# Local attention: sines' table in PSUM, no unread products in the rotations, batch 0's first scores ahead of the last unit's turning

## What was changed

- The sines' table is copied by ScalarE once per stage from SBUF into PSUM (bank 3 of batch 1), and VectorE's product reads it there. Both batches' q now turn through bank 3 of batch 0 (TQ), so a turning also waits for the copies of the unit before it.
- The FILL products are gone.
- scores(0, 0) is issued between the turnings of units 6 and 7; ScalarE does exps(0, f, 0) behind the copies of unit 6, ahead of those of unit 7.
- VectorE forms rotB of unit 0 ahead of the sums of squares of unit 1. In stage 7 the v projection of unit 0 goes ahead of the q, k projection of unit 1. The definitions of scores and exps move up.

```diff
--- before.py
+++ after.py
@@ -216,6 +216,9 @@
         Vn = [t[:, :].rearrange("p (t h d) -> p t h d", t=NT, h=LH) for t in big]
 
 
+        tabS_psum = bank[1][3].rearrange("p (t a d) -> p t a d", t=NT, a=2)
+        TQ = bank[0][3]
+
         Vs = [t[:, :].rearrange("p (t h d) -> p t h d", t=NT, h=LH) for t in big2]
         qrT = [t[:, :].rearrange("p (a s) -> p a s", a=NPAIR) for t in qbuf]
 
@@ -305,6 +308,7 @@
 
         kept_ready = sem("kept_ready")
         tab_ready = sem("tab_ready")
+        tab_psum = sem("tab_psum")
         qkv_psum = pair("qkv_psum")
         sq_sb = pair("sq_sb")
         ss_ready = pair("ss_ready")
@@ -335,7 +339,6 @@
 
         v, sc, te, gp = nc.vector, nc.scalar, nc.tensor, nc.gpsimd
         XC = {0: 0, 4: 1, 6: 2}
-        FILL = 3
 
         sS_x = [t[:, :, :].rearrange("p a c -> p (a c)") for t in sS]
         PT = [[prT[b][:, n * S:(n + 1) * S] for n in range(4)] + [sS_x[b][:, n * S:(n + 1) * S] for n in range(3)]
@@ -1668,46 +1671,6 @@
                                     W["lLqkv"][:, l, j * LHD:(j + 1) * LHD], start=True, stop=True)
                 ins.then_inc(v_psum[b] if 2 in which else qkv_psum[b], 1)
 
-            for u in range(2):
-                if u and k == 7:
-                    turn_normed(pe, k, 1, X[1])
-                pe.wait_ge(yT_sb[u], YT_AT.index(k) + 1)
-                project(u, (0, 1))
-            for u in range(2):
-                project(u, (2,))
-            pe.wait_ge(qn_ready[0], NT * l + 1)
...
-                if u in (B * NT - 3, B * NT - 2):
-
-                    for _ in range(FILL):
-                        te.matmul(bank[b][0 if u + 2 == B * NT else 3][:, :], ones_sq[:, :], W["lLqkv"][:, l, 0:LHD],
-                                  start=True, stop=True)
-
             def scores(t, b):
 
 
@@ -1716,7 +1679,8 @@
                     pe.wait_ge(p_sb[b], XS + 2 * n)
                 else:
                     pe.wait_ge(loc_ready, 1)
-                    pe.wait_ge(qkT_sb[b], NT * (l + 1))
+                    pe.wait_ge(qn_ready[b], NT * (l + 1))
+                    pe.wait_ge(qkT_sb[b], NT * l + 1)
                 for w in range(2):
                     for f in range(2):
 
@@ -1734,6 +1698,47 @@
                                             stop=c == FH - 1)
                             if c == FH - 1 and w:
                                 ins.then_inc(s_psum[b], 1)
+
+            for u in range(2):
+                if u and k == 7:
+                    turn_normed(pe, k, 1, X[1])
+                    project(0, (2,))
+                pe.wait_ge(yT_sb[u], YT_AT.index(k) + 1)
+                project(u, (0, 1))
+            if k != 7:
+                project(0, (2,))
+            project(1, (2,))
+            pe.wait_ge(qn_ready[0], NT * l + 1)
+            project(2, (0, 1))
+            for u in range(B * NT):
+                t, b = divmod(u, B)
+                n = NT * l + t
+                pe.wait_ge(rot_ready[b], 2 * n + 1)
+                pe.wait_ge(rotB_ready[b], n + 1)
+                if t:
+                    pe.wait_ge(qkT_sb[b], n)
+                if u:
+                    pe.wait_ge(qkT_sb[1 - b], NT * l + (u - 1) // B + 1)
+                pe.wait_ge(v_sb[b], n + 1)
+
+                for part in (rotA, rotB):
+                    for c in range(NPAIR):
+                        te.matmul(TQ[:, c * P:(c + 1) * P], part[b][:, 0, 2 * c:2 * c + 2, :], ident[:, :],
+                                  start=(part is rotA and c == 0), stop=(part is rotB and c == NPAIR - 1))
+                pe.wait_ge(kr_ready[b], n + 1)
+                for c in range(NPAIR):
+                    ins = te.transpose(bank[b][2][:, c * P:(c + 1) * P], rotA[b][:, 1, 2 * c:2 * c + 2, :],
+                                       ident[:, :])
+                ins.then_inc(qkT_psum[b], 1)
+                if u + 3 < B * NT:
+                    t1, b1 = divmod(u + 1, B)
+                    pe.wait_ge(qn_ready[b1], NT * l + t1 + 1)
+                    project(u + 3, (0, 1))
+                if u + 2 < B * NT:
+                    pe.wait_ge(qkT_sb[b], n + 1)
+                    project(u + 2, (2,))
+                if u == B * NT - 2:
+                    scores(0, 0)
 
             def finish_tile(t, b, part):
                 n = NT * l + t
@@ -1778,8 +1783,7 @@
                                         v_of[b][:, t, 2 * c + f, :], start=True, stop=True)
                 ins.then_inc(o_psum[b], 1)
 
-            for b in range(B):
-                scores(0, b)
+            scores(0, 1)
             for t in range(NT):
                 for b in range(B):
                     turn(t, 0, b)
@@ -1832,6 +1836,14 @@
                 act.wait_ge(ss_ready[b], NT * l + t + 1)
                 sc.activation(ssc[b][:, :, :], ss[b][:, :, :], ACT.Sqrt).then_inc(norm_sb[b], 1)
 
+            def exps(t, f, b):
+                act.wait_ge(sub_sb[b], 2 * (NT * l + t) + f + 1)
+                for c in range(FH):
+                    at = f * FH + c
+                    ins = sc.activation(Pn[b][f][:, c * P:(c + 1) * P], bank[b][f][:, c * P:(c + 1) * P], ACT.Exp,
+                                        bias=mx[b][:, at:at + 1])
+                ins.then_inc(p_sb[b], 1)
+
             turned(0)
 
             sc.activation(table[:, :], zeros[:, :], ACT.Sqrt)
@@ -1842,6 +1854,9 @@
                 turned(1)
                 squares(0)
             norms(0)
+            act.wait_ge(tab_ready, l + 1)
+            act.wait_ge(yT_sb[1], YT_AT.index(k) + 1)
+            sc.activation(tabS_psum, tabS, ACT.Copy).then_inc(tab_psum, 1)
             squares(1)
             norms(1)
             for u in range(2):
@@ -1851,13 +1866,16 @@
                 t, b = divmod(u, B)
                 n = NT * l + t
                 act.wait_ge(qkT_psum[b], n + 1)
-                sc.activation(qrT[b][:, :, t * P:(t + 1) * P], bank[b][3][:, :].rearrange("p (c q) -> p c q", c=NPAIR),
+                sc.activation(qrT[b][:, :, t * P:(t + 1) * P], TQ.rearrange("p (c q) -> p c q", c=NPAIR),
                               ACT.Copy)
                 sc.activation(krT[b][:, :, WIN + t * P:WIN + (t + 1) * P],
                               bank[b][2][:, :].rearrange("p (c q) -> p c q", c=NPAIR), ACT.Copy)\
                     .then_inc(qkT_sb[b], 1)
                 if u + 2 < B * NT:
                     norms(u + 2)
+                if u + 2 == B * NT:
+                    for f in range(2):
+                        exps(0, f, 0)
                 if u + 3 == B * NT:
 
                     sc.activation(table[:, :], zeros[:, :], ACT.Exp)
@@ -1865,14 +1883,6 @@
                     squares(u + 3)
                 if u + 2 < B * NT:
                     values(u + 2)
-
-            def exps(t, f, b):
...
 
             def turned_copy(t, f, b):
                 m = 2 * (NT * l + t) + f
@@ -1885,9 +1895,8 @@
                 act.wait_ge(oT_psum[b], NT * l + t + 1)
                 sc.activation(oT[b][:, :], bank[b][2][:, :], ACT.Copy).then_inc(oT_sb[b], 1)
 
-            for b in range(B):
-                for f in range(2):
-                    exps(0, f, b)
+            for f in range(2):
+                exps(0, f, 1)
             for t in range(NT):
                 for f in range(2):
                     for b in range(B):
@@ -1932,8 +1941,7 @@
 
             square_sums(0)
             normalise(0)
-            square_sums(1)
-            dve.wait_ge(tab_ready, l + 1)
+            dve.wait_ge(tab_psum, l + 1)
             for u in range(B * NT):
                 t, b = divmod(u, B)
                 n = NT * l + t
@@ -1943,9 +1951,11 @@
                 for h in range(2):
                     ins = v.tensor_tensor(rotB[b][:, :, :, h * H2:(h + 1) * H2],
                                           qn[b][:, :, :, (1 - h) * H2:(2 - h) * H2],
-                                          tabS[:, t, :, h * H2:(h + 1) * H2].rearrange("p a (u d) -> p a u d", u=1)
+                                          tabS_psum[:, t, :, h * H2:(h + 1) * H2].rearrange("p a (u d) -> p a u d", u=1)
                                           .to_broadcast([P, 2, LH, H2]), ALU.mult)
                 ins.then_inc(rotB_ready[b], 1)
+                if u == 0:
+                    square_sums(1)
                 if u + 1 < B * NT:
                     normalise(u + 1)
                 if u + 2 < B * NT:
```

## What the kernel has to compute

```python
h = shift_token(x); qkv = h @ wqkv                 # 128 -> 3 x 512, 8 heads of 64
q = l2norm(q) * qs;  k = l2norm(k) * ksc
q = q * cos * scale + rotate_half(q) * sin * scale
k = k * cos / scale + rotate_half(k) * sin / scale
# windows of 64 queries, each sees its own window and the one before
sim = einsum('bhwid,bhwjd->bhwij', bq * 8, bk);  sim = where(mask, -max, sim)
attn = softmax(sim);  o = einsum('bhwij,bhwjd->bhwid', attn, bv)
x = x + o @ wo
# then layer norm, a gated feed-forward layer, and x + ...
```

## Baseline

| | before |
|---|---|
| time, median of 3 (lowest to highest) | 590.37 us (589.95 to 591.42) |
| profiled execution: its time, its span | 588.28 us, 586.5 us |
| busy: PE, DVE, ACT, POOL | 521.4, 384.5, 261.7, 130.3 us |
| products that nobody reads, L1708 | 24 passes, 592 ns each |
| window 380 to 390 us: PE, DVE, ACT, POOL busy | 7.04, 2.58, 6.29, 3.65 us, granted clock 0.96 |
| window 390 to 430 us: PE, DVE, ACT busy | 35.55, 18.21, 24.80 us, granted clock 0.97 |

### Its profile

How to read it: one execution, slowest core, us unless ns; L and a number is a source line. 1 busy time by engine, 2 the same in 40 slices (tenths; PEclk the granted TensorE clock), 3 DMA queues, 4 the chain that set the end, 5 groups by cost and what they waited for, 6 DMA issues and landing times. The chain is left out here.

```text
span 586.5 us, 9743 instructions
## 1 busy us (share of the span) xinstructions
PE 521.4 (89%) x3848; PEld 340.4 (58%) x3849; DVE 384.5 (66%) x889; ACT 261.7 (45%) x574; POOL 130.3 (22%) x153
## 2 busy tenths in 40 slices
PE   4899879967899999999989799978899799988897
PEld 3555357635455466666664456567765366667754
DVE  5877986998766845544695699735453599544452
ACT  2165665423265322222245455456742544466641
POOL 4731113100200000000150177810010287500010
PEclk9999798778999999999999999989999999989999
DMA  8500000000000000000420000500000000500000
GB/s 303 201 2 1 1 2 0 0 1 1 1 1 2 0 1 2 0 1 0 181 89 1 0 1 1 129 1 2 2 2 0 0 2 17 113 1 3 2 1 36
DMA packets 6087, 16.14 MB, mean 28 GB/s; under 512 B 2144, under 2 KB 3177, under 8 KB 5274
## 3 DMA queue, kind: packets, MB, share of 16 engines
q1 hardware_dynamic: 6042, 15.52, 8.4%
HBM read 11.27 MB, written 0.52 MB: 20 GB/s over the span
## 5 line engine op out<-in xcount | busy, mean ns | idle before, releaser
L393 POOL TENSOR_TENSOR rstd<-veps,neg_half 128x4 f32<-128x4 f32 x20 | 21.2, 1060 | 331.7 <-DVE veps L359 331.7
L1633 POOL TENSOR_TENSOR rotAbuf<-qnbuf,wdT_buf 128x512 f32<-128x512 f32 x32 | 47.7, 1512 | 40.6 <-issue 29.2
L1667 PE MATMUL bank<-late_buf,yT 128*128 128x512 f32 x96 | 44.7, 600 | 7.4 <-ACT yT L1806 4.4
L1521 ACT ACTIVATE big<-bank,w_mb 128x512 f32<-128x512 f32 x32 | 22.0, 687 | 59.5 <-PE bank L1461 59.5
L1581 DVE SCALAR_TENSOR_TENSOR big<-bank,w_mb,big 128x512 f32<-128x512 f32 x32 | 24.0, 750 | 31.4 <-ACT big L1521 31.4
L1944 DVE TENSOR_TENSOR rotBbuf<-qnbuf,wtmp 128x512 f32<-128x512 f32 x32 | 39.2, 1264 | 0.1
L1873 ACT ACTIVATE prT<-bank,mx 128x128 f32<-128x128 f32 x128 | 34.5, 394 | 9.7 <-DVE mx L1960 9.7
L770 DVE TENSOR_REDUCE qnbuf<-bank 128x8 f32<-128x616 f32 (+1 forms) x36 | 35.4, 1011 | 3.8 <-PE bank L563 3.0
L1960 DVE TENSOR_REDUCE mx<-bank 128x4 f32<-128x512 f32 x32 | 20.6, 686 | 22.9 <-PE bank L1732 22.8
L1498 PEld LDWEIGHTS bank<-late_buf,big 128*128 128x128 f32 x256 | 30.6, 192 | 6.6 <-issue 6.5
L1460 PE MATMUL bank<-yT,late_buf 128*128 128x512 f32 x64 | 33.1, 599 | 0.0
(11 more groups left out here) (306 smaller groups left out, 1151.0 us busy)
## 6 DMA issues: line engine op xcount, KB each, us to landing
late_buf<-in_mL SPq DMA_DIRECT2D x3, 1024.0 KB
big<-big SPq DMA_DIRECT2D x4, 520.0 KB, 5.7
big<-big SPq DMA_DIRECT2D x4, 390.0 KB, 3.8
late_buf<-in_lLqkv SPq DMA_DIRECT2D x1, 1536.0 KB, 6.5
w_keys<-in_keys SPq DMA_DIRECT2D x1, 979.5 KB
w_query<-in_query SPq DMA_DIRECT2D x1, 768.0 KB, 6.9
late_buf<-in_lLw SPq DMA_DIRECT2D x1, 682.0 KB, 8.6
X<-in_x SPq DMA_DIRECT2D x2, 256.0 KB, 5.0
```

The costliest lines, as they stand in the source:

```text
L1633: gp.tensor_tensor(rotA[b][:, a, :, :], qn[b][:, a, :, :], tabC[:, t, a:a + 1, :].to_broadcast([P, LH, LD]), ALU.mult)\
L1667: ins = te.matmul(bank[b][j][:, :], yT[b][:, t * P:(t + 1) * P], W["lLqkv"][:, l, j * LHD:(j + 1) * LHD], start=True, stop=True)
```

## Forecast, written ahead of the run

VectorE was taken to bound a unit's preparation, with TensorE the limit after the change. Per stage 2 us from the units and 6 us from the preparation's end, over two stages 16 us: 590.4 to about 574.5 us, range 571 to 581.

## Timing with the edit

Run time went down by 3.3%.

The changed kernel takes 569.9 us (median of 4 runs, 569.73 to 574.15; the three besides the highest within 0.3 us) against 590.46 us (4 runs, 589.95 to 591.42): ratio 0.9667, 95% interval 0.9621 to 0.9714. The profiled execution took 570.01 us with a span of 568.2 us, 18.3 us less span than before.

The account below looks back on a forecast made before the run.

Parts of the forecast that it names:

- VectorE limits a unit, the table in PSUM frees it, TensorE limits it next, for 2 us a stage: Preparing q, k, v: VectorE falls from 5.27 to near 4.2 us a unit; TensorE then limits, some 2 us a stage gained.
- The product takes 1.52 us with GpSimd idle, so about 1.4 us from PSUM: VectorE's sines' product: 1.52 us with GpSimd idle, 2.53 beside its products; about 1.4 us expected with the table in PSUM.
- The end of the preparation gives 6 us a stage: From first unread product to tile 0's last exponential: 16.0 us before, 10.1 expected after, so 6 us a stage.
- forecast with 1 to 2 us: End of preparation: GpSimd's last sum comes 1 to 2 us earlier, its products no longer slowed; condition for the 6 us.
- The copy of the table falls into idle time of ScalarE: Local attention stages: ScalarE's added copy of the sines' table falls into its idle time; no cost entered in the sum.
- The unread products might have held the clock up, near 606 us: Without unread products TensorE runs at 1.2 GHz for 20 us, losing 16 us a stage, near 606 us; slower given 0.03.
- the sum's last one, 590.4 less 16: Whole kernel: (2 + 6) x 2 = 16 us over two attention stages, taken from 590.4 to give about 574.5 us.

## Afterwards

### Why the prediction was right in the change's own terms and missed the time

The kernel went from 590.46 to 569.9 us. The forecast was 574.5 us, in 571 to 581. A unit is one tile of 128 tokens of one batch, and its turning is TensorE's work of bringing its q and k into the transposed form. The main cause of the gain is the end of the preparation of q, k and v in the two attention stages: 5.7 and 5.6 us, from the start of unit 5's turning to the first values, the first products of the probabilities with v (21.1 to 15.5 us). The shorter period of a unit (5.27 to 4.80 us) gives 2.3 and 2.2 us more, the starts of the stages 0.5 us. Together 16.2 us, where the forecast summed 16. A further 2.3 us between the two profiles are TensorE's clock.

- *VectorE limits a unit, the table in PSUM frees it, TensorE limits it next, for 2 us a stage*: right. With the table alone in PSUM the period was 4.80 us and the stretch over five units 2.3 us shorter. TensorE's own work takes that long: the last two turnings of the kernel before start 4.80 us apart (375.45 and 380.25 us) with no wait between them. VectorE's relief was smaller than forecast, near 4.5 us of work a unit (23.64 us busy in 25) and not 4.2, as short instructions of it now lengthen beside GpSimd (the clamp in the last section). Beside GpSimd the sines' product fell from 2.53 to 1.27 us, and GpSimd's pair from 2.95 to 2.51 us. The Trainium skill (page "SBUF — State Buffer", section "SBUF: two separate sides") says that a VectorE instruction with two SBUF inputs and a GpSimd instruction that reads SBUF take one shared pair of ports in turn, each for the whole instruction. The trace agrees in both durations, as with its table in PSUM VectorE's product has only one SBUF input left.
- *The product takes 1.52 us with GpSimd idle, so about 1.4 us from PSUM*: the reading was off. That pair started at 340.30 us, and GpSimd's product (two from 338.17, 2.50 us) ended at 340.67. A single one took 0.68 us at its shortest, as it does from PSUM (0.68). So moving the table made it no faster in itself; it only took the collision away. This did not matter to the sum, as TensorE sets the period.
- *The end of the preparation gives 6 us a stage*: 5.7 measured. Its parts, in stage 7: the unread products left out alone gave 1.9 us, the table alone 0.1, both 3.6, and the earlier scores 2.1 more. So the table and the missing products are worth more together than apart, and the reason is GpSimd's last sum for k. With the products alone gone TensorE waits for it; with the table in PSUM it ends 1.9 us earlier behind the start of unit 5's turning (9.9 for 11.7 us), as was forecast with 1 to 2 us. With both, and the scores in their old place, it is no longer what the last turning waits for: that is ScalarE's copies out of the bank that both batches share, 1.38 us of idle time, and the sum itself would have let it end 0.3 us earlier.
- *The copy of the table falls into idle time of ScalarE*: right. It took 0.58 us in a wait of ScalarE that was 1.83 us before and 1.34 us after. The first turning of stage 7 came 17.0 us behind the output products of the cross-attention stage ahead of it, against 17.2 before.
- *The unread products might have held the clock up, near 606 us*: did not happen. Without them alone the kernel took 587.3 us against 589.8, and the clock around the first values was 0.83 both ways. The mean clock of these runs was a little lower, 0.959 against 0.965 in the median; what lowered it is not shown.
- **The step that failed is the sum's last one, 590.4 less 16**: it put the clock's part in the gain at nothing. It carried the old kernel's clock over and priced it in one direction only, as a loss. The trace of before had shown the falls: a granted clock of 0.83 over 386 to 396 us, and 2.00 us for values that take 1.17 us at full clock. In the profile after there is no fall there, which gave 1.5 and 0.8 us, so 18.3 us between the two spans. With the two waits ahead of the first values filled with unread products, the kernel before lost its falls too and took 586.1 us instead of 589.8. That the changed kernel's profile in this series is free of these falls was luck, as a second series shows below. The other 2.2 us of the 20.5 lie in the baseline: its profiled run took 588.28 us, 2.2 below that median, and its runs in all series reach from 585.2 us at a mean clock of 0.977 to 592.8 us at 0.957.

The change does not remove the falls, though: in a second series it took 572.84 us against 589.3 us, 16.5 us faster and inside the forecast range, its falls behind the same waits back. The eight runs of the changed kernel have 571.3 us as their median. How much of the first series' 20.5 us was the draw of the clock is settled by this to a few microseconds, not to one; why the clock falls in one run and not in another with the same waits stays open. Part of the draw lies where the change does not reach: ahead of stage 7, with the same code, the eight profiles are up to 3.4 us apart (the last output products of the stage before start between 323.63 and 327.02 us). The range reached only 3.5 us below the forecast, while single runs of the kernel before lay up to 4.6 us below their median of 589.8 us.

### What to carry to other kernels

When two engines slow each other over SBUF, an operand moved to PSUM can free both, and what that is worth is the gap to the next engine's limit: here 1.3 us of a product's time became 0.47 us a unit. Unread products on the limiting engine cost only what the next wait behind it leaves (1.9 of 5.1 us), so take them away together with what feeds that wait. Before summing from a trace, see whether its slow products stand in a stretch at the lower clock, and put the clock into the range in both directions.

### What the runs showed of the hardware

In stage 7 of the kernel before, TensorE was idle for 1.4 and 0.9 us ahead of the first values, with 0.66 us of products between, and behind that its granted clock went to 1.2 GHz for 3.4 us. In stage 9 it fell for as long, but already behind the first of the two waits: the products between took 1.07 us. In the profiles of both kernels with the waits filled to 0.55 and 0.43 us it stayed at 1.00. The Trainium skill (page "TensorE: Matmul & The Clock Gate", section "HAM oscillation — how this bites in real kernels") tells of waits for data between groups of products that let the clock fall, so that the next group starts slow. The traces show such falls, but the same waits went without a fall in one profile of the changed kernel and with one in the other (1.17 and 1.99 us for the same products).

A small VectorE instruction can be held as long as GpSimd's product lasts. In the changed kernel's timeline the clamp of 16 norms a partition took 1.26 us beside GpSimd's sum, and both ended within 0.02 us of each other:

```profile
364.83 1.27 POOL L1641 TENSOR_TENSOR rotAbuf<-rotAbuf,rotBbuf 128x512 f32<-128x512 f32 x1
364.86 1.26 DVE L1933 TENSOR_SCALAR rs<-ssc 128x16 f32<-128x16 f32 x1 [0.39 <-ACT ssc L1837]
```

In the kernel before the same clamp took 0.16 to 0.18 us each time; in the changed kernel 0.17 to 1.26 us, with a median of 0.38. TensorE was not delayed here: the next two turnings started 4.80 and 4.52 us behind the ones before them (361.22, 366.02 and 370.54 us), without a wait.
